# Routed experts with resident weights and tiles of 128 rows

### Which function is being tuned?

```python
vals, idx = jax.lax.top_k(probs, TOP_K)            # TOP_K = 2 of N_EXPERTS = 8
gates = jnp.sum(jax.nn.one_hot(idx, N_EXPERTS, dtype=x.dtype) * vals[..., None], axis=-2)
hs = jax.nn.gelu(jnp.einsum('btd,fd->btf', x, Ws1) + bs1)
acc = jnp.einsum('btf,df->btd', hs, Ws2) + bs2      # shared expert, an earlier stage
h = jax.nn.gelu(jnp.einsum('btd,efd->btef', x, W1) + b1)
y = jnp.einsum('btef,edf->bted', h, W2) + b2
acc = acc + jnp.einsum('bted,bte->btd', y, gates)
return SCALE * acc
```

### What does the change do?

In `experts` a tile has 128 rows in place of 256 (71 tiles in place of 39). The weights of all eight experts are loaded once into one SBUF tensor, in order, and matmuls and biases address their expert's part by a register. The GELU is evaluated once per chunk into float32, with VectorE casting to fp16 and then subtracting, in four units of two chunks. The rows are fetched on ScalarE's queue. In `where` the wait for scatters stays at "all but the last tile before this one"; its place in VectorE's order moves from after the weighing of the tile before to ahead of it. In `ffn0` the fill of `sorted` is issued from ScalarE's queue. In `attention` the memset of the first `k_st` follows the norm's statistics, and that of the second comes after the first projection.

```diff
-TILE = 256
+TILE = 128
...
-                for i in range(2):
-                    nc.vector.memset(k_st[i][KROWS:ROWS], MAX_K).then_inc(consts, 1)
                 row_rstd(nc, dve, k, v_eps, tmp, step, root)
+                nc.vector.memset(k_st[0][KROWS:ROWS], MAX_K).then_inc(consts, 1)
...
+                    nc.vector.memset(k_st[1][KROWS:ROWS], MAX_K).then_inc(consts, 1)
...
-                sp.wait_ge(blank_done, 2)
-                sp.dma_start(t["sorted"].rearrange("(n p) r -> p n r", p=P),
-                             blank[:].unsqueeze(1).to_broadcast([P, NRT * TILE // P, ROW])).then_inc(fill_sent, 16)
...
+                act.wait_ge(blank_done, 2)
+                act.dma_start(t["sorted"].rearrange("(n p) r -> p n r", p=P),
+                              blank[:].unsqueeze(1).to_broadcast([P, NRT * TILE // P, ROW])).then_inc(fill_sent, 16)
...
+        w = a.sb("w", [P, E * 2 * HALF], F16)
+        b1, b2 = a.sb("b1", [P, E * FC], F32), a.sb("b2", [P, E * D], F16)
...
+                def load(e):
+                    sp.dma_start(w[:, 2 * HALF * e:2 * HALF * (e + 1)],
+                                 t["w_split"][e].rearrange("p w n -> p (w n)")).then_inc(w_in[e], 16)
+
+                load(0)
+                sp.dma_start(b1[:], t["L1_b1"][0:E].rearrange("e p f -> p e f")).then_inc(b_in, 16)
+                sp.wait_ge(clear, 1)
+                sp.dma_start(b2[0:2, :].rearrange("s (e d) -> s e d", e=E), t["b2_split"].rearrange("e s d -> s e d"))\
+                    .then_inc(b_in, 16)
+                for e in range(E):
+                    if e < E - 1:
+                        load(e + 1)
+                    sp.wait_ge(w_in[e], 16)
+                    sp.sem_inc(ready, 1)
...
                     hold(pool, y_done, j + 1, k.held[2])
-                    hold(pool, sent, 16 * QT * j, k.held[2])
-                    for q in range(QT):
-                        nc.gpsimd.indirect_dma_start(out_rows, bass.IndirectOffsetOnAxis(ap=dest[:, par, q:q + 1], axis=0),
-                                                     y[par][:, q, :], None, bounds_check=TOK - 1, oob_is_err=False,
-                                                     compute_op=ALU.add).then_inc(sent, 16)
+                    hold(pool, sent, 16 * j, k.held[2])
+                    nc.gpsimd.indirect_dma_start(out_rows, bass.IndirectOffsetOnAxis(ap=dest[:, par, 0:1], axis=0),
+                                                 y[par][:], None, bounds_check=TOK - 1, oob_is_err=False,
+                                                 compute_op=ALU.add).then_inc(sent, 16)
...
+                def w1(ex, part, kt, f):
+                    return w[:, bass.ds(2 * HALF * ex + part * KT * FF + kt * FF + f * P, P)]
+
+                def w2(ex, part, f):
+                    return w[:, bass.ds(2 * HALF * ex + HALF + part * FC * D + f * D, D)]
...
+                    for i in range(PER):
+                        f = PER * u + i
+                        lhs = [(w1(ex, 0, kt, f), w1(ex, 1, kt, f)) for kt in range(KT)]
+                        mm = pair_product(nc, hid[u][:, i * TILE:(i + 1) * TILE], lhs, rhs, True, True)
+                    mm.then_inc(h_full, 1)
...
+                    pe.wait_ge(h_done, UNITS * j + u + 1)
+                    for i in range(PER):
+                        f = PER * u + i
+                        lhs = [(h_hi[:, u, i * TILE:(i + 1) * TILE], h_lo[:, u, i * TILE:(i + 1) * TILE])]
+                        last = f == FC - 1
+                        mm = pair_product(nc, out[par][:, 0:D], lhs, [(w2(ex, 0, f), w2(ex, 1, f))], f == 0, last,
+                                          (k.ones[:], b2[:, bass.ds(D * ex, D)]) if last else None)
                     mm.then_inc(used, 1)
...
+                    for u in range(UNITS):
+                        if u + AHEAD < UNITS:
+                            hidden(cur, u + AHEAD, ex)
                         elif nxt is not None:
-                            hidden(nxt, f + AHEAD - FC)
-                        project(cur, f)
-                        if f == TURN_AT and nxt is not None:
+                            if u + AHEAD == UNITS:
+                                ex_nxt = expert_of(nc.tensor, nxt)
+                            hidden(nxt, u + AHEAD - UNITS, ex_nxt)
+                        if u == 0 and nxt is not None:
                             turn(nxt)
-
-                drive(nc.tensor, turn, both)
+                        project(cur, u, ex)
...
-                    nc.scalar.activation(h_f[:, f % SLOTS, :], hid[f % SLOTS][:, 0:TILE], ACT.Gelu_apprx_tanh, bias=b1[par][:, f:f + 1])
-                    wait_pos(act, used, n - SLOTS + 1)
-                    nc.scalar.activation(h_hi[:, f % SLOTS, :], hid[f % SLOTS][:, 0:TILE], ACT.Gelu_apprx_tanh, bias=b1[par][:, f:f + 1])\
-                        .then_inc(h_hi_done, 1)
-
-                def both(nxt, cur):
+                    wait_pos(act, h_done, n - UNITS + 1)
+                    for i in range(PER):
+                        f = PER * u + i
+                        ins = nc.scalar.activation(h_f[:, u, i * TILE:(i + 1) * TILE], hid[u][:, i * TILE:(i + 1) * TILE],
+                                                   ACT.Gelu_apprx_tanh, bias=b1[:, bass.ds(FC * ex + f, 1)])
+                    ins.then_inc(h_f_done, 1)
...
                 def where(tl):
 
                     h, par = tl
                     j = 2 * h + par
                     dve.wait_ge(x_in[par], 16 * (h + 1))
-                    wait_pos(dve, sent, 16 * QT * (j - 1))
-                    nc.vector.tensor_scalar(is1[:, par], xg[par][:, :, D + 2], expert_f[:, bass.ds(j, 1)], None, ALU.is_equal)\
-                        .then_inc(g_step, 1)
-                    nc.vector.tensor_tensor(gate[:, par], xg[par][:, :, D], xg[par][:, :, D + 1], ALU.subtract)\
+                    wait_pos(dve, sent, 16 * (j - 1))
+                    nc.vector.tensor_scalar(is1[:, par], xg[par][:, D + 2:D + 3], expert_f[:, bass.ds(j, 1)], None,
+                                            ALU.is_equal).then_inc(g_step, 1)
...
+                def split(tl, u):
                     h, par = tl
-                    n = FC * (2 * h + par) + f
+                    n = UNITS * (2 * h + par) + u
+                    dve.wait_ge(h_f_done, n + 1)
+                    wait_pos(dve, used, n - UNITS + 1)
+                    nc.vector.tensor_copy(h_hi[:, u, :], h_f[:, u, :]).then_inc(h_hi_done, 1)
                     dve.wait_ge(h_hi_done, n + 1)
-                    nc.vector.tensor_tensor(h_lo[:, f % SLOTS, :], h_f[:, f % SLOTS, :], h_hi[:, f % SLOTS, :], ALU.subtract)\
-                        .then_inc(h_done, 1)
+                    nc.vector.tensor_tensor(h_lo[:, u, :], h_f[:, u, :], h_hi[:, u, :], ALU.subtract).then_inc(h_done, 1)
 
...
-                    for q in range(QT):
-                        ins = nc.vector.tensor_scalar(y[par][:, q, :], out[par][:, q * D:(q + 1) * D],
-                                                      gate[:, par, q:q + 1], None, ALU.mult)
-                    ins.then_inc(y_done, 1)
-
-                def both(nxt, cur):
+                    nc.vector.tensor_scalar(y[par][:], out[par][:, 0:D], gate[:, par, 0:1], None, ALU.mult)\
+                        .then_inc(y_done, 1)
+
+                def first(tl):
+                    where(tl)
+                    turned_lo(tl)
+
+                def both(nxt, cur, far, ex):
                     h, par = cur
                     if isinstance(h, int) and h == 0 and par == 0:
-                        for f in range(AHEAD):
-                            low(cur, f)
-                    where(cur)
-                    for f in range(FC):
-                        if nxt is not None and f == TURN_AT + 1:
+                        for u in range(AHEAD):
+                            split(cur, u)
+                    for u in range(UNITS):
+                        if u + AHEAD < UNITS:
+                            split(cur, u + AHEAD)
+                        elif nxt is not None:
+                            split(nxt, u + AHEAD - UNITS)
+                        if nxt is not None and u == LOW_AT - 1:
                             turned_lo(nxt)
-                        if f + AHEAD < FC:
-                            low(cur, f + AHEAD)
-                        elif nxt is not None:
-                            low(nxt, f + AHEAD - FC)
+                        if nxt is not None and u == 2:
+                            where(nxt)
                     weigh(cur)
```

More of the change, by code:

```diff
@@ L375, in project @@
                         load_ctx(gr)
-                    sp.wait_ge(consts, 2)
+                    sp.wait_ge(consts, 1)
                     keep(gr, 0)
@@ L382, in project @@
                         load_ctx((0, 1))
+                    sp.wait_ge(consts, 2)
                 def both(nxt, cur, prev, after):
@@ L1660, in experts @@
 def experts(nc, k, t, expert_f, expert_i):
-    QT = TILE // P
-    TURN_AT = 2
```

(166 more changed lines are left out.)

35 lines of the change are left out of this document (10 added, 25 removed).

### What did one profiled run look like?

The page is one execution under the profiler, slowest core; times in us unless marked ns, Lnnn a source line. Parts: engine busy times, 40 slices in busy tenths (PEclk is TensorE's granted clock), DMA queues, the critical chain, the costliest instruction groups (busy, mean ns, idle before and its releaser), DMA issues. The chain is left out here.

```text
span 1529.5 us, 39014 instructions
## 1 busy us (share of the span) xinstructions
PE 1306.9 (85%) x13108; PEld 1025.2 (67%) x13108; DVE 932.4 (61%) x2168; ACT 943.9 (62%) x1899; POOL 724.6 (47%) x590
## 2 busy tenths in 40 slices
PE   0598999756899936799988689999799999999997
PEld 0277777553566623677776556666688888888886
DVE  8278888673677753678877675555344444444443
ACT  2277888633777822677767466666466666666664
POOL 6368797621777741667667107710132322223222
PEclk9789999858899977999998589999899999999999
DMA  4356465008110003643452139975778878788782
GB/s 152 83 132 121 83 141 98 18 40 276 36 31 27 27 15 84 107 89 69 84 98 30 56 111 308 317 259 206 253 232 234 238 216 245 222 237 240 223 244 68
DMA packets 119120, 219.86 MB, mean 144 GB/s; under 512 B 19637, under 2 KB 100215, under 8 KB 104312
## 3 DMA queue, kind: packets, MB, share of 16 engines
q1 hardware_dynamic: 101424, 201.48, 46.0%
q0 software_dynamic: 14304, 16.93, 5.9%
q10 hardware_dynamic: 3304, 0.30, 0.2%
HBM read 151.24 MB, written 68.99 MB: 144 GB/s over the span
## 5 line engine op out<-in xcount | busy, mean ns | idle before, releaser
L419 POOL TENSOR_TENSOR att_p_lo<-att_p_f,att_p_hi 128x512 f16<-128x512 f32 x256 | 289.6, 1157 | 103.7 <-ACT att_p_hi L685 102.5
L1737 POOL DMA_INDIRECT out<-exp_y,exp_dest x78 | 125.0, 1603 | 325.4 <-issue 288.7
L1818 ACT ACTIVATE exp_h_f<-exp_hid,exp_b 128x256 f32<-128x256 f32 x312 | 148.1, 475 | 160.5 <-PE exp_hid L250 128.6
L1867 DVE TENSOR_TENSOR exp_h_lo<-exp_h_f,exp_h_hi 128x256 f16<-128x256 f32 x312 | 128.6, 422 | 165.8 <-ACT exp_h_hi L1820 165.8
L684 ACT ACTIVATE att_p_f<-att_score_t 128x512 f32<-128x512 f32 x256 | 156.4, 611 | 60.7 <-PE att_score_t L527 55.8
L782 DVE TENSOR_REDUCE att_neg_mx<-att_score 128x4 f32<-128x512 f32 x256 | 165.7, 677 | 39.8 <-PE att_score L511 39.3
L248 PE MATMUL exp_hid<-exp_xt_hi,exp_w 128*128 128x256 f16 x624 | 170.9, 274 | 2.0 <-DMA exp_w<-w_split 2.0
L249 PE MATMUL exp_hid<-exp_xt_lo,exp_w 128*128 128x256 f16 x624 | 170.9, 274 | 0.0
L250 PE MATMUL exp_hid<-exp_xt_hi,exp_w 128*128 128x256 f16 x624 | 170.8, 274 | 0.0
L248 PE MATMUL exp_out<-exp_w,exp_h_hi 128*128 128x256 f16 x624 | 170.5, 273 | 0.4 <-DVE exp_h_lo L1867 0.4
L250 PE MATMUL exp_out<-exp_w,exp_h_lo 128*128 128x256 f16 x624 | 170.1, 273 | 0.0
(11 more groups left out here) (277 smaller groups left out, 3817.4 us busy)
## 6 DMA issues: line engine op xcount, KB each, us to landing
exp_w<-w_split SPq DMA_DIRECT2D x78, 1024.0 KB, 5.4
qk<-att_qk SPq DMA_DIRECT2D x32, 512.0 KB, 3.2
disp_raw<-L_w SPq DMA_DIRECT2D x16, 1024.0 KB, 8.2
w_split<-disp_cut SPq DMA_DIRECT2D x16, 1024.0 KB, 5.2
early_q_st<-qk SPq DMA_DIRECT2D x96, 128.0 KB, 4.9
att_k_st<-qk SPq DMA_DIRECT2D x48, 256.0 KB, 8.0
sorted<-ffn_blank SPq DMA_DIRECT2D x1, 10140.0 KB, 33.7
exp_xg<-sorted SPq DMA_DIRECT2D x39, 260.0 KB, 3.7
```

The costliest lines, as they stand in the source:

```text
L419: nc.gpsimd.tensor_tensor(p_lo[:, bi % 2, j, :], p_f[:, j, :], p_hi[:, bi % 2, j, :], ALU.subtract).then_inc(plo_done, 1)
L1818: nc.scalar.activation(h_f[:, f % SLOTS, :], hid[f % SLOTS][:, 0:TILE], ACT.Gelu_apprx_tanh, bias=b1[par][:, f:f + 1])
L1867: nc.vector.tensor_tensor(h_lo[:, f % SLOTS, :], h_f[:, f % SLOTS, :], h_hi[:, f % SLOTS, :], ALU.subtract)\
```

### How long did it take before?

| | |
|---|---|
| time, median of 3 executions | 1526.99 us (1525.46 to 1528.93) |
| the profiled execution | 1531.54 us, its span 1529.5 us |
| TensorE busy | 1306.9 us (85%), mean granted clock 0.919 |
| VectorE busy | 932.4 us (61%) |
| ScalarE busy | 943.9 us (62%) |
| GpSimd busy | 724.6 us (47%) |
| DMA | 219.86 MB moved, 144 GB/s over the span |
| first fetch of `experts` issued | 1073.82 us |
| last matmul of `experts` ended | 1518.7 us |

### What was predicted before the run?

The prediction took the experts' loop of scatter, landing and gate work as the bound: 1527 + 54 + 3 - 16 - 15 = 1553 us, likeliest put at 1545 for shorter landings, 8 times in 10 within 1485 to 1585 us.

### Faster or slower?

The edit cost 9.8% of the run time.

| | before | after |
|---|---|---|
| time, median | 1526.22 us (1525.13 to 1528.93, 4 runs) | 1675.98 us (1671.3 to 1681.29, 4 runs) |
| span of the profiled execution | 1529.5 us | 1679.6 us |
| first fetch of `experts` issued | 1073.82 us | 1040.57 us |
| from there to the end | 455.7 us | 639.0 us |
| a tile of `experts` in the steady part | 11.2 us for 256 rows | 8.69 us for 128 rows |

The ratio is 1.0979, 95% interval 1.0939 to 1.1019: the change makes the kernel 150 us slower. Everything ahead of the routed experts became 33 us faster, and their stage 183 us slower.

A forecast was written before the change was run, and what follows sets the result against it.

The forecast's parts named there:

- Direction, slower: Whole kernel: forecast to become slower by over 0.2%, chance 0.66, against 0.30 for faster and 0.04 for within 0.2%.
- loop of scatter, landing and gate work: Routed experts: next tile's gate work waits until the previous tile's scatter lands, and the next scatter waits behind it; 54 us more.
- 5.5 us of TensorE: Routed experts: 48 matmuls of 128 columns, 25 of 256 and two transposes per tile; 393 us for 71 tiles, 43 us less.
- One tile lasts at least 6.9 us: Routed experts: weighing 0.45, scatter start 1.0, gate work 0.6, cast with subtraction 0.8, waits 0.2, landing 3.8; 490 us for 71 tiles.
- The stage's head, 3 us: Start of the routed experts' stage: the 2 MB load there adds about 3 us.
- The fill off the queue of the small loads, 16 us: First mixture: the sorted rows' fill holds small loads behind it, TensorE idle 15 us; moving it saves about 16 us.
- the memsets, 15 us: Each attention layer: two 3.5 us memsets stand ahead of the norm; moving them saves 7 to 8 us twice, 15 in all.
- The strongest way to the other side: Routed experts: scatter lands in about 2.7 us, loop hides behind TensorE at 5.7 us a tile, 405 us; kernel about 1468 us.

### Why was the prediction wrong?

The main cause, shown by runs: TensorE's instruction stream. The changed kernel works out the address of each weight operand from a register that is loaded from SBUF, 49 addresses a tile, each an instruction of its own. With all these addresses made constant and nothing else changed it took 1563.4 us in place of 1676.0, 112 us less; with those of the first product alone, 1565.7 us; with register addresses kept but the loads of the expert's number (and 9 of the 49 addresses) taken away, 1583.7 us. The two costs aren't added, as each of the two alone brings the tile from 8.7 us to 7.2 us or less, near the next bound at 6.9 us. That bound is why the kernel with constant addresses is still 36 us slower than the kernel before (1527.3 us).

Point by point:

- **Direction, slower: right, but not for the reason given, so by luck. Size and range: wrong.** 1545 us was said, at most 1585; it took 1676. The loss was to come from a loop of scatter, landing and gate work; with the scatters taken out the changed kernel still took 1661.0 us.
- **The step that failed** is the price of TensorE's own work, "5.5 us of TensorE" a tile, which took a matmul of 128 columns at half the time of one of 256 and priced its address at nothing. The array's time was right: with constant addresses three matmuls started 0.17 us apart. In the changed kernel it was 0.25 us as soon as the instruction stream had no lead, that is, no longer ran ahead of the array, and a unit of 12 took 1.03 us on average in place of 0.67. Besides, TensorE stood three times in two tiles while an expert's number was loaded, about 1.1 us from start to start in place of 0.11. The tile was 8.7 us; slower units and gaps are about 1.4 us each of the 3.2 us above 5.5. The experts of the kernel before had constant addresses and couldn't show it, but its routing could: there matmuls of 8 columns have register addresses too, two weight addresses for three matmuls and one output address for six. In the trace of the kernel before, the first of each three starts at:

```profile
868.97 0.18 PE L248 MATMUL prep_lg<-keep_wr_hi,rows_xt_hi 128*128 128x8 f16 x1
...
869.21 0.18 PE L248 MATMUL prep_lg<-keep_wr_hi,rows_xt_hi 128*128 128x8 f16 x1
...
869.48 0.18 PE L248 MATMUL prep_lg<-keep_wr_hi,rows_xt_hi 128*128 128x8 f16 x1
```

That is 0.24 and 0.27 us for three matmuls of 8 columns, against 0.08 us behind the transposes of the same stage (872.09 to 872.17). So the price of two addresses, about 0.25 us, could be read before the change, and 0.17 us of array work doesn't cover it.
- **"One tile lasts at least 6.9 us" by the loop of scatter, landing and gate work: its figures were about right, its place in the path wrong.** The landing measured 3.8 us, as put. But at 8.7 us a tile the loop hides: with the scatters taken out of the changed kernel, 1661.0 us, 15 us less, and mostly in the stage's head. It comes out once the addresses are constant and the loads of the number gone: 1566.4 us with scatters, 1511.6 without. The 6.91 us a tile measured there agree with the forecast's 6.9 in part by chance: the gate work waited for a landing in 27 of 58 tiles only, and without scatters the tile falls to 6.4 us and not to 5.5. There matmuls, GELU, cast and subtraction wait for each other in turn, and ScalarE stands 2.0 us once in two tiles in its own stream, which issues a fetch and loads the expert's number too. That it is this stand which holds the 6.4 us was not tested. The forecast took one chain at a time and left out this one.
- **The stage's head, 3 us: too small.** The changed kernel has two landings of 11.6 and 10.2 us there, beside the load of all weights, against 3.8 us later. Without the scatters about 10 us of TensorE's work more was done up to 1100 us.
- **The fill off the queue of the small loads, 16 us, and the memsets, 15 us: right.** The experts' first fetch was issued at 1040.6 us in place of 1073.8, 33 us earlier. TensorE's first matmul came at 33.2 us in place of 40.9, the second attention's first one at 535.5 in place of 569.2, 8 us more than the 26 us gained at the end of the stage ahead of it, and TensorE's hole in the first mixture went: from 365 to 385 us it was busy for 20 us of 20, before for 5.1. The issue of the first small load took 1.06 us in place of 27.11. The Trainium skill, page "Trainium Kernel Development and Optimization", section "Key Constraints", says that DMAs of several engines' queues run on the same 16 DMA engines and interleave, so that issuing from several engines only saves issue time. The traces agree: it was the issue of the small load that was held. After the change this load's data was in use at 351.9 us, while the fill, issued at 338.7, moved until 371.1; the fill itself landed in 33.7 us before and 32.4 after.
- **The strongest way to the other side**, 1468 us with TensorE as the bound at 5.7 us a tile, wasn't reached even with addresses, loads and scatters all taken away (1511.6 us).

The sum that came out: 33 us back ahead of the stage; in the stage 183 us lost, since 71 tiles of 8.69 us stand where 39 of 11.2 us stood (617 for 436 us).

### What carries over to other kernels?

Count the operands that a diff addresses by a register, per matmul, and set them beside the array's time of that matmul: here two addresses for three matmuls of 128 columns set the pace (0.25 us for 0.17), and under matmuls of 256 columns they didn't show. If another stage of the trace at hand has short matmuls with register addresses, its starts give the price before the change is made. Smaller tiles save padding but halve the array work over which each instruction's fixed work is spread, and here 9% fewer rows went with 41% more time. When several chains run side by side, price each one, the instruction stream of every engine too, and take the largest; a chain that is priced correctly can still be hidden.

### What did the runs show of the hardware that was not expected?

- A busy share says little on a stream of instructions that start late: TensorE was busy for 86 us in 100 both with 867 and with 1085 matmuls.
- Loading a register of TensorE from SBUF cost nothing visible in the time where all addresses were constant (1563.4 us with the loads, 1566.4 without). Where addresses were worked out from registers, taking the loads out gave 92 us back, 0.9 us for each of 105, though the load itself takes 0.30 us; 9 addresses a tile and a wait went with them.
- An address worked out from a register is an instruction of its own in TensorE's stream (3479 fewer instructions with constant addresses, 49 a tile). Two of them for three matmuls took about 0.25 us, with matmuls of 128 columns as with those of 8.
- A scatter of 128 rows landed in 3.8 us with the DMA share at 0.19 and in 4.1 us with it at 0.80 (medians), but took 10 to 12 us beside the load of 16 MB of weights.
